# Graph network: SyncE fetches seven tiles a quarter row by row instead of six

### Which function is being tuned?

```python
def _conv(x, row, col, edge_type, edge_weight, W, b):      # three times, 6250 nodes, 206250 edges
    deg = segment_sum(ones, col); d = where(deg > 0, deg ** (-0.5), 0)
    norm = d[row] * d[col] * edge_weight
    xw = einsum('ni,tio->tno', x, W)                        # four types, 128 channels
    out = segment_sum(xw[edge_type, col] * norm[:, None], row) + b
    return leaky_relu(out, 0.01)
z1 = _conv(x, ...); z2 = _conv(z1, ...); z3 = _conv(z2, ...)
x = layernorm(x + (x + z1 + z2 + z3) / 4)
# then one attention layer over the same edges (2 heads of 64), segment softmax by dst,
# x = layernorm(x + attention(x))
```

### What was edited?

SyncE's tiles are now every 57th column of a quarter (56, 113, ..., 398: seven instead of six); in the first layer column 56 of the first quarter is left to GpSimd. The three layers together have 83 SyncE tiles instead of 71, and 12 gathers of GpSimd fewer. The row numbers were written to device memory six columns at a time, one DMA for each quarter; now each column is written singly, one SyncE tile ahead. The 13 loads of the attention layer's source plane, which stood ahead of the second layer's fetches, are now issued one at each of its first 13 SyncE tiles.

```diff
-BY_ROWS = range(1, CSPANS, 2)
+BY_ROWS = range(56, CCOLS, 57)
...
-def by_rows(layer, q):
-
-    c, u = divmod(q, CSPANS)
-    return u in BY_ROWS and (layer > 0 or q >= RING_TURNS)
+def by_rows(layer, tile):
+
+    return tile % CCOLS in BY_ROWS and (layer > 0 or tile >= RING)
...
-            def list_rows(c):
-
-                own = slice(c * len(BY_ROWS), (c + 1) * len(BY_ROWS))
-                first = c * CCOLS + BY_ROWS.start * TURN + TURN - 1
+            def list_row(tile):
+
+                c, col = divmod(tile, CCOLS)
+                n = c * len(BY_ROWS) + BY_ROWS.index(col)
                 sp.wait_ge(s_idx, c + 1)
-                sp.dma_start(row_lists[own, :].rearrange("m e -> e m"),
-                             rec_idx[:, first:(c + 1) * CCOLS:BY_ROWS.step * TURN],
+                sp.dma_start(row_lists[n:n + 1, :].rearrange("o e -> e o"), rec_idx[:, tile:tile + 1],
                              allow_slow_non_contiguous=True).then_inc(s_listed, 16)
-                sp.wait_ge(s_listed, 16 * (c + 1))
...
+            def load_planes(n):
+                sp.dma_start(planes[:, n, :, :], groups[n]).then_inc(s_src, 16)
...
+                if layer == 1:
+                    for tile in range(RING):
+                        if by_rows(layer, tile):
+                            list_row(tile)
+                    sp.wait_ge(s_listed, 16 * len(own))
                 if not layer:
-                    list_rows(0)
+                    list_row(own[0])
+                    sp.wait_ge(s_listed, 16)
...
                     if n + 1 < len(own):
-                        c = own[n + 1] // CSPANS
-                        if not layer and c > q // CSPANS:
-                            list_rows(c)
+                        if not layer:
+                            list_row(own[n + 1])
+                            sp.wait_ge(s_listed, 16 * (n + 2))
                         call_list(own[n + 1])
+                    if layer == 1 and n < CSPANS:
+                        load_planes(n)
...
-                    if q >= RING_TURNS:
-                        sp.wait_ge(s_copied, layer * GRP.steps + ring_free(q, TURN - 1))
+                    if tile >= RING:
+                        sp.wait_ge(s_copied, layer * GRP.steps + ring_free(*divmod(tile, TURN)))
...
-            for n in range(CSPANS):
-                sp.dma_start(planes[:, n, :, :], groups[n]).then_inc(s_src, 16)
...
-                if u == len(FOURS) - 1 and by_rows(layer, q):
+                if any(by_rows(layer, TURN * q + t) for t in FOURS[u]):
...
-                            if t < TURN - 1 or not by_rows(layer, q):
+                            if not by_rows(layer, tile):
```

More of the change, by code:

```diff
@@ L542, in _, with call_list @@
                 sp.dma_start(tiles[:, 4 * c:4 * c + 4, :], gcn_tiles[c]).then_inc(s_tile[c], 16)
-            def list_rows(c):
-                own = slice(c * len(BY_ROWS), (c + 1) * len(BY_ROWS))
-                first = c * CCOLS + BY_ROWS.start * TURN + TURN - 1
+            groups = by_dst[0][0:EDGES_PAD, 0].rearrange("(n g p t) -> n p g t", n=CSPANS, p=P, t=GAT.tiles)
+            planes = src_plane[:, :].rearrange("p (n g t) -> p n g t", n=CSPANS, t=GAT.tiles)
+            called, moved = 0, 0
+            def list_row(tile):
+                c, col = divmod(tile, CCOLS)
+                n = c * len(BY_ROWS) + BY_ROWS.index(col)
                 sp.wait_ge(s_idx, c + 1)
-                sp.dma_start(row_lists[own, :].rearrange("m e -> e m"),
-                             rec_idx[:, first:(c + 1) * CCOLS:BY_ROWS.step * TURN],
+                sp.dma_start(row_lists[n:n + 1, :].rearrange("o e -> e o"), rec_idx[:, tile:tile + 1],
                              allow_slow_non_contiguous=True).then_inc(s_listed, 16)
-                sp.wait_ge(s_listed, 16 * (c + 1))
-            called, moved = 0, 0
-            def call_list(q):
+            def call_list(tile):
                 nonlocal called
-                c, u = divmod(q, CSPANS)
-                n = c * len(BY_ROWS) + BY_ROWS.index(u)
+                c, col = divmod(tile, CCOLS)
+                n = c * len(BY_ROWS) + BY_ROWS.index(col)
                 sp.dma_start(row_list[:, called % 2, :], row_lists[n:n + 1, :]).then_inc(s_called[called % 2], 16)
                 called += 1
+            def load_planes(n):
+                sp.dma_start(planes[:, n, :, :], groups[n]).then_inc(s_src, 16)
             def fetch_rows(layer):
@@ L565, in fetch_rows @@
                 table = gcn_tables[layer % 2]
-                own = [q for q in range(SORT.steps) if by_rows(layer, q)]
+                own = [tile for tile in range(COLS) if by_rows(layer, tile)]
+                if layer == 1:
[3 more added lines that the diff above has]
+                    sp.wait_ge(s_listed, 16 * len(own))
                 if not layer:
-                    list_rows(0)
+                    list_row(own[0])
+                    sp.wait_ge(s_listed, 16)
                 call_list(own[0])
@@ L573, in fetch_rows @@
                     sp.wait_ge(s_copied, layer * GRP.steps)
-                for n, q in enumerate(own):
+                for n, tile in enumerate(own):
                     w = moved % 2
@@ L590, in fetch_rows @@
                     sp.wait_ge(s_by_row[layer], 16 * P * (n + 1))
-                    if q >= RING_TURNS:
-                        sp.wait_ge(s_copied, layer * GRP.steps + ring_free(q, TURN - 1))
+                    if tile >= RING:
+                        sp.wait_ge(s_copied, layer * GRP.steps + ring_free(*divmod(tile, TURN)))
                     if moved:
                         sp.wait_ge(s_moved, 16 * moved)
-                    sp.dma_start(g_rows[:, (TURN * q + TURN - 1) % RING, :], staged[:, w, :]
+                    sp.dma_start(g_rows[:, tile % RING, :], staged[:, w, :]
                                  ).then_inc(s_moved, 16)
@@ L600, in _ @@
             write_table(1, gcn_wide[1])
-            groups = by_dst[0][0:EDGES_PAD, 0].rearrange("(n g p t) -> n p g t", n=CSPANS, p=P, t=GAT.tiles)
-            planes = src_plane[:, :].rearrange("p (n g t) -> p n g t", n=CSPANS, t=GAT.tiles)
-            for n in range(CSPANS):
-                sp.dma_start(planes[:, n, :, :], groups[n]).then_inc(s_src, 16)
             fetch_rows(1)
@@ L793, in pass_landed @@
                 pool.wait_ge(s_g[u], 16 * gathered[u])
-                if u == len(FOURS) - 1 and by_rows(layer, q):
+                if any(by_rows(layer, TURN * q + t) for t in FOURS[u]):
                     pool.wait_ge(s_moved, 16 * sum(by_rows(*at) for at in itertools.product(
-                        range(3), range(SORT.steps)) if at <= (layer, q)))
+                        range(3), range(COLS)) if at <= (layer, TURN * q + FOURS[u][-1])))
                 pool.sem_inc(s_land, len(FOURS[u]))
```

### What does the profiler show before the change?

How to read it: one execution, slowest core, us unless ns; L and a number is a source line. 1 busy time by engine, 2 the same in 40 slices (tenths; PEclk the granted TensorE clock), 3 DMA queues, 4 the chain that set the end, 5 groups by cost and what they waited for, 6 DMA issues and landing times.

```text
span 14863.0 us, 185858 instructions
## 1 busy us (share of the span) xinstructions
PE 5416.9 (36%) x32765; PEld 4144.8 (28%) x32766; DVE 4603.1 (31%) x12940; ACT 4064.7 (27%) x12236; POOL 6317.6 (43%) x6450
## 2 busy tenths in 40 slices
PE   6732232323232322333232232322324444444444
PEld 5522221212221222222222122221213444343443
DVE  9921111112121111111121111111214555555556
ACT  5421111112121111111121121111213444444445
POOL 2653434343334343434433444444443444444443
PEclk9855555555565555555565555555555666666666
DMA  1111111111121111111111111111111222222222
GB/s 45 40 37 27 36 27 35 27 34 28 28 65 33 29 33 27 34 28 33 29 62 28 33 29 32 31 31 32 30 33 51 67 67 67 67 66 67 66 67 63
DMA packets 462319, 619.03 MB, mean 42 GB/s; under 512 B 244333, under 2 KB 280033, under 8 KB 461945
## 3 DMA queue, kind: packets, MB, share of 16 engines
q0 software_dynamic: 206560, 424.30, 11.5%
q1 hardware_dynamic: 255385, 191.42, 4.0%
HBM read 437.33 MB, written 51.29 MB: 33 GB/s over the span
## 4 chain that ended last, share of the span: by engine, by line
SPq 41%; issue 32%; DVE 11%; another core or an unknown queue 10%; DVEq 3%; PE 2%; DMA 1%; ACT 0%; ACTq 0%; POOLq 0%
SPq L588 36%; SPq L583 4%; DVEq L1685 2%; DVE a_miss L1798 2%; DVE a_max L1803 1%; DVE a_msg L1849 1%; DVE acc L1869 1%; DVE lo_hot L1343 1%; DMA staged<-gcn_table 1%; DVE a_lo L1891 1%; DVE state L1856 1%; DVE a_drop L1844 1%; DVE v_hot L1468 1%; DVE a_sum L1826 0%
## 5 line engine op out<-in xcount | busy, mean ns | idle before, releaser
L818 POOL DMA_INDIRECT g_rows<-gcn_table,rec_idx x4672 | 4410.8, 944 | 5908.3 <-issue 5751.7
L993 ACT ACTIVATE g_step<-g_rows,rec_w 128x128 f32 x5580 | 1862.7, 392 | 8364.6 <-issue 4227.9
L1277 PE MATMUL bank<-g_step,g_hot 128*128 128x128 f32 x7440 | 1663.8, 394 | 2737.2 <-ACT g_step L993 1461.0
L1715 DVE TENSOR_TENSOR acc<-acc,bank 128x512 f32 x930 | 639.4, 688 | 5614.6 <-remote 3148.7
L844 POOL DMA_INDIRECT a_roll<-gat_table,src_plane x1612 | 1520.8, 943 | 1915.9 <-ACT a_cand L1018 1469.6
L1277 PEld LDWEIGHTS bank<-g_step,g_hot 128*128 128x128 f32 x7440 | 1426.8, 286 | 3106.4 <-issue 3106.4
L1277 PE MATMUL wide<-g_step,g_hot 128*128 128x128 f32 x3720 | 820.7, 389 | 1526.9 <-issue 824.1
L1272 PE MATMUL bank<-zeros 1*128 1x512 bf16 x930 | 482.4, 519 | 2111.3 <-DVE acc L1715 1568.1
L1277 PEld LDWEIGHTS wide<-g_step,g_hot 128*128 128x128 f32 x3720 | 705.0, 283 | 1712.7 <-issue 1712.7
L1715 DVE TENSOR_TENSOR acc<-acc,wide 128x512 f32 x465 | 319.3, 687 | 2779.5 <-remote 1382.3
L1018 ACT ACTIVATE a_cand<-a_miss,a_rows 128x128 f32<-128x128 bf16 x3608 | 1095.7, 386 | 40.1 <-remote 30.4
(11 more groups left out here) (272 smaller groups left out, 5613.2 us busy)
## 6 DMA issues: line engine op xcount, KB each, us to landing
staged<-gcn_table SPq DMA_DIRECT2D x9088, 0.5 KB
a_rows<-a_roll SPq DMA_DIRECT2D x451, 264.0 KB
g_rows<-gcn_table,rec_idx POOLq DMA_INDIRECT x4672
gcn_table<-rows SPq DMA_DIRECT2D x147, 256.0 KB
a_roll<-gat_table,src_plane POOLq DMA_INDIRECT x1612
e_dst<-by_dst_dst SPq DMA_DIRECT2D x451, 2.0 KB
g_rows<-staged SPq DMA_DIRECT2D x71, 64.0 KB
gat_table<-acc SPq DMA_DIRECT2D x7, 462.0 KB
```

Of the source, the lines that this page charges most:

```text
L818: pool.indirect_dma_start(out=g_rows[:, tile % RING, :], out_offset=None, in_=gcn_tables[layer % 2], in_offset=bass.IndirectOffsetOnAxis(a ...
L993: last = nc.scalar.activation(g_step[:, j, k, :].unsqueeze(1), g_rows[:, bass.ds(slots[k], 1), :], ACT.Copy, scale=rec_w[:, bass.ds(q.at(0 ...
L1277: last = nc.tensor.matmul(sums_of(j)[:, bass.ds(places[k], D)], g_hot[:, j % 3, k, :], g_step[:, j % 3, k, :], start=False, stop=(k == GP ...
L1715: V.tensor_tensor(dst_ap, dst_ap, sums_of(j).rearrange("p (k d) -> p k d", k=GP), ALU.add).then_inc(s_gadd, 1)
```

### How long did it take before?

| | us |
|---|---|
| time, median of 3 (14859.98 to 14861.98) | 14861.3 |
| the profiled execution's own time | 14864.73 |
| its span | 14863.0 |
| GpSimd busy | 6317.6 (43%) |
| TensorE matmul busy | 5416.9 (36%) |
| VectorE busy | 4603.1 (31%) |
| ScalarE busy | 4064.7 (27%) |
| share of the chain that ended last: SyncE's queue, line 588 (row fetches) | 36% |
| idle time of GpSimd before the gathers of line 818 | 5908.3 |

### Did it help?

| | before | after |
|---|---|---|
| median of 8 runs each, side by side | 14862.48 us | 15670.24 us |
| span of the profiled execution | 14863.0 | 15666.2 |
| GpSimd busy | 6317.6 | 6312.1 |
| idle of GpSimd before its layer gathers, without the first 31 of each layer | 5908.3 | 6546.9 |
| the same with them | 6066.6 | 6837.3 |

What follows compares the result with a forecast made beforehand. GpSimd's nearly fixed 64 us stall at each SyncE tile was taken to bound the layers. 14861 - 15 (gathers) + 768 (stalls) + 100 (layer ends) + 10 (index columns, plane loads) gave some 15725 us, range 15610 to 15820.

Steps and rivals of the forecast that it cites:

- Each SyncE tile costs the path a nearly fixed 64 us: Message-passing layers: SyncE does little while GpSimd gathers, so GpSimd stalls about 64 us per SyncE tile, however many gathers lie between.
- Twelve stalls more at 64 us, 768 us, and twelve gathers less, 15 us: Three layers, 4 tiles each: 12 added SyncE tiles cost 768 us; 12 GpSimd gathers of 1.25 us fewer save 15 us.
- About 100 us more, as 27 gathers a layer come ahead of the last SyncE tile: Layer ends: 27 gathers that ran under the next table's 92.29 us write now precede the last SyncE tile, 34 us a layer.
- The single index columns and the plane loads, 10 us together: Layer one's single columns and layer two's spread plane loads fall into SyncE's slow stretch beside GpSimd; 10 us together.
- The rival, that the stall depends on the ring or the consumers, with 14846 us: SyncE's tile shortens more than the interval (93-slot ring or consumers set the stall): 14846 us; within 0.2% was given 0.03.
- the main term: Layers: 12 more SyncE tiles, each costing the path a nearly fixed 64 us, 768 us more.

### Why was the prediction right?

The main cause of the slowdown is the number of tiles that SyncE fetches: each one holds GpSimd, which fetches the others, for 63 to 67 us, and the change has 12 more of them. In the traces, twelve stalls of 63.4 us less twelve gathers of 1.25 us are 746 of the 803 us that the span grew. With the seventh column of each quarter given back to GpSimd and nothing else undone, the kernel took 1.0090 of the time before instead of 1.0542: 672 of the 808 us.

- *"Each SyncE tile costs the path a nearly fixed 64 us": right.* After the change the stall is 63.4 us in the third layer, with 57 gathers between two stalls as with 53 or 61. Its reason was read rightly too: SyncE gets little done while GpSimd gathers (4.3 us a row, against 0.49 us alone). With SyncE's rows held until GpSimd had at most eight gathers left before it stood, the 128 rows took 74 us instead of 131.
- *Twelve stalls more at 64 us, 768 us, and twelve gathers less, 15 us: right in kind and size.* From its first gather to the next layer's, the second layer grew by 254 us; four stalls less four gathers are 249. Giving the seventh column back returned less, 672 us instead of 753, mostly because 54 gathers then follow each layer's last SyncE tile where the change has none, and each layer's end grows by more than they last: by 90 us in the first and second layer and by 128 in the third, where 54 gathers are 68.
- *About 100 us more, as 27 gathers a layer come ahead of the last SyncE tile: wrong, the term is nil or a little less.* The gathers did come ahead: the second layer's stretch up to its last move (SyncE's DMA that puts a finished tile into its ring slot) grew by 285 us, some 35 us more than four stalls less four gathers. But the stretch behind the last move became shorter by as much: 63.3 us instead of 94.8 between the second and third layer, the table's 49 writes in 61 us instead of 92. Behind the third layer it became shorter by more, 61.6 us instead of 120.0. The step that failed took the 92 us of the table's write for fixed, and the gathers for free under them. The prediction counted 31 gathers there; the trace has 27 behind the last move before the change, and none after.
- *The single index columns and the plane loads, 10 us together: the first is 79 us.* SyncE waits 8 us for each of 27 columns, and each adds about 3 us to the stall. With one DMA for each quarter the ratio was 1.0489 instead of 1.0542. The plane loads weren't run by themselves; the stalls beside them are some 64 us, less than 1 us over those of the third layer.
- The term for the 27 gathers was some 100 us too much, and the one for the index columns some 70 too little. In part they cancel, so the forecast of 15725 us stands 55 us from the measured 15670 by luck as well as by the main term.
- *The rival, that the stall depends on the ring or the consumers, with 14846 us: wrong for this change*, but not empty. With no SyncE tiles at all the kernel took 12324.93 us where the one before took 14804.61 on the same chip, and GpSimd waited 1705.9 us for ring slots. The ring is the next limit, some way under the stalls.

So the traces place nearly all of the growth: 746 us are the twelve stalls less the twelve gathers; some 77 are in the first layer, where the single index columns are (79 us by the run without them); 5 are in the second; and the third is 25 short, behind its last move. Why the third layer's end gains more than the others wasn't taken apart.

The Trainium skill, in DMA: Bandwidth & Descriptors, section "Issuing engines are not separate DMA queues", says that issuing from several engines at once saves only the time the sequencer takes to issue. Here it saves only a small part of that: a tile's 128 rows at 0.49 us take SyncE some 63 us, and overlap with some 70 us of gathers saves 9 us an interval. Perfetto Trace Analysis of the Trainium skill, section "DMA Optimizations", says that where descriptor generation is the bottleneck, balancing over engines may help. Here it did not: with 71 tiles given to SyncE the kernel is 2480 us slower than with none. In the kernel with none, GpSimd's gathers weren't the only limit: it waited 1705.9 us for ring slots.

### What carries over to other kernels?

Work given to a second queue is worth its time beside the first, not its time alone: look at the same instructions in a stretch where the other engine is busy and in one where it stands. If a wait at the meeting point keeps its length while the work before it grows from 61 to 92 gathers, the two don't overlap, and each such meeting has a fixed price. And what seems to run for free under another stretch, here 27 gathers under a table's write of 92 us, may be what makes that stretch long: without them it took 61 us.

### What did the runs show of the hardware?

- Beside back-to-back indirect DMAs of GpSimd (one in 1.25 us), every instruction of SyncE's queue takes about 1.4 us, a register move of 29 ns included: 0.7 us of duration and 0.7 us of gap. The rate holds with three instructions a row (4.3 us) and with one (1.4 us). It sets in some microseconds after the gathers start again (in the third layer five rows 0.4 us apart from 8871.99, then slower ones, and from 8884 on 4 us apart) and stays for some 10 us after the last gather was issued (at 8942.33; SyncE's rows are 4 us apart up to 8949.11 and 0.4 us apart from 8953). Whether it is GpSimd's building of descriptors or the traffic of its gathers that does it wasn't told apart.
- A write of one column of 128 four-byte numbers to device memory, waited for, holds SyncE for 8 us (4047.27 to 4055.53), and one of six columns for 11 us (706.20 to 717.26 before the change).
